# GNN kernel, relational layer: one gathered tile of every 64 fetched row by row by the sync engine, and all landings passed on by GpSimd

### Which function is being tuned?

```python
dst = (3125 * uniform(50000) ** 2.0).astype(int32)      # then sorted; src is in the same order
# relational layer, the second of two
W_rel = einsum('rb,bio->rio', w_comp, weight)            # 64 matrices out of 16 bases
h_all = einsum('ni,rio->nro', x, W_rel)
msg = h_all[src, etypes] * norm
agg = segment_sum(msg, dst, num_segments=N)
out = relu(agg + h_bias + x @ loop_weight)
# here x is the layer's normed input h2; the result is added to x2
```

### Which lines change?

In every round of 64 the tile `j` = 62, 126, 190, 254, 318 and 382 (`BY_SP`) is no longer gathered by GpSimd. The sync engine fetches its 128 rows one by one: it loads four byte offsets at a time from `src_row` into registers and starts a DMA of 512 bytes for each. The six lists of sources are loaded into SBUF and multiplied by 512 on VectorE first. For each such tile but the first it waits until its own earlier rows have landed and until VectorE has finished with the tile that held the place before (`j` - 64). The sync engine no longer counts landings on; GpSimd does, each time for the tile that lies 8 (`LAG`) behind the one that it has just gathered, the sync engine's tiles included and in order. The gathers share 16 semaphores where each place had its own.

```diff
@@ -34,6 +34,7 @@
 I32 = mybir.dt.int32
 I16 = mybir.dt.int16
 U16 = mybir.dt.uint16
+U8 = mybir.dt.uint8
 ALU = mybir.AluOpType
 ACT = mybir.ActivationFunctionType
 AX = mybir.AxisListType
@@ -88,6 +89,9 @@
 BANK_BITS = 3
 GRING = 64
 GSTEP = 4
+LAG, TURNSTILES = 8, 16
+ROW_BYTES = FEAT * 4
+BY_SP = tuple(range(GRING - 2, NT, GRING))
 BATCH = 5
 STARTS = (0, 5, 10, 15, 19, 23, NG)
 NB = len(STARTS) - 1
@@ -337,6 +341,8 @@
             assert at3[0] <= stage_f.shape[1]
             return stage_f[:, at3[0] - n:at3[0]]
 
+        src_row = stage_f[0:1, 0:len(BY_SP) * P].bitcast(I32)
+        h2_bytes = h2_dram.rearrange("n f -> (n f)").bitcast(U8)
         ws_f = carve_stage(S)
         turn_i = carve_stage(TURNS + 1).bitcast(I32)
         turn_f = carve_stage(TURNS + 1)
@@ -422,8 +428,11 @@
         x2_in = sem("x2_in")
         h2_turned = sem("h2_turned")
         h2_copied = sem("h2_copied")
-        g_in = [sem(f"g_in{i}") for i in range(GRING)]
+        g_in = [sem(f"g_in{i}") for i in range(TURNSTILES)]
         gathered = sem("gathered")
+        src_in = sem("src_in")
+        src_scaled = sem("src_scaled")
+        rows_got = sem("rows_got")
         pair_in = sem("pair_in")
         slots2 = sem("slots2")
         pairs2 = sem("pairs2")
@@ -526,19 +535,31 @@
             for b in range(2):
                 sp.wait_ge(h2_st[b], 16 * ((NB + 1 - b) // 2))
             sp.dma_start(h2[:], h2_dram.rearrange("(g p) f -> p g f", p=P)).then_inc(h2_in, 16)
+            for r, j in enumerate(BY_SP):
+                sp.dma_start(src_row[:, r * P:(r + 1) * P],
+                             src[(NT - 1 - j) * P:(NT - j) * P].unsqueeze(0)).then_inc(src_in, 16)
             for b in range(2):
                 sp.wait_ge(x2_st[b], 16 * ((NB + 1 - b) // 2))
             sp.dma_start(x2[:], x2_dram.rearrange("(g p) f -> p g f", p=P)).then_inc(x2_in, 16)
 
 
             sp.addr_align(BLOCK, offset=0, max_nops=0)
-            with sp.Fori(0, NT // GRING) as k:
-                for i in range(GRING):
-                    sp.wait_ge(g_in[i], (k + 1) * 16)
-                    sp.sem_inc(gathered, 1)
-            for i in range(NT % GRING):
-                sp.wait_ge(g_in[i], 16 * (NT // GRING + 1))
-                sp.sem_inc(gathered, 1)
+            sp.wait_ge(src_scaled, 1)
+            freed_at = sp.alloc_register("freed_at")
+            for r, j in enumerate(BY_SP):
+                if r:
+                    sp.wait_ge(rows_got, 16 * P * r)
+                    freed = NT - 1 - (j - GRING)
+                    sp.load(freed_at, tab_tile[0:1, freed:freed + 1])
+                    sp.wait_ge(pair_in, sp.snap(freed_at, min_val=1, max_val=2 * S))
+                    sp.sem_inc(passed, 1)
+                for first in range(0, P, 4):
+                    row_at = [sp.alloc_register(f"row{r}_{first + i}") for i in range(4)]
+                    sp.load(row_at, src_row[:, r * P + first:r * P + first + 4])
+                    for i in range(4):
+                        row = sp.snap(row_at[i], donate=True, min_val=0, max_val=(N - 1) * ROW_BYTES)
+                        sp.dma_start(gring[first + i:first + i + 1, (j + 1) % GRING, :].bitcast(U8),
+                                     h2_bytes[ds(row, ROW_BYTES)].unsqueeze(0)).then_inc(rows_got, 16)
 
 
             for i, (lo, hi) in enumerate(OUT_PARTS):
@@ -659,15 +680,35 @@
             pool.wait_ge(cols_made, 2)
             place = pool.alloc_register("tile_place")
 
+            own = [j for j in range(NT) if j not in BY_SP]
+
+            def turnstile(j):
+
+                nth = own.index(j)
+                return g_in[nth % TURNSTILES], 16 * (nth // TURNSTILES + 1)
+
             def gather(j):
 
+                if j in BY_SP:
+                    return
                 tile = NT - 1 - j
                 pool.indirect_dma_start(out=gring[:, (j + 1) % GRING, :], out_offset=None, in_=h2_dram,
                                         in_offset=bass.IndirectOffsetOnAxis(ap=src_col[:, tile:tile + 1], axis=0)
-                                        ).then_inc(g_in[j % GRING], 16)
+                                        ).then_inc(turnstile(j)[0], 16)
+
+            def pass_on(j):
+
+                if j in BY_SP:
+                    pool.wait_ge(rows_got, 16 * P * (BY_SP.index(j) + 1))
+                else:
+                    pool.wait_ge(*turnstile(j))
+                pool.sem_inc(gathered, 1)
+
 
             for j in range(GRING):
                 gather(j)
+                if j >= LAG:
+                    pass_on(j - LAG)
             for first in range(GRING, NT, GSTEP):
                 last = min(first + GSTEP, NT) - 1
                 freed = NT - 1 - (last - GRING)
@@ -676,6 +717,9 @@
                 pool.sem_inc(passed, 1)
                 for j in range(first, last + 1):
                     gather(j)
+                    pass_on(j - LAG)
+            for j in range(NT - LAG, NT):
+                pass_on(j)
 
 
         @block.vector
@@ -949,6 +993,9 @@
 
 
             step(dve.tensor_copy(ps[:, IOTA_BANK, 0:WIN], iota16[:, 0:WIN]))
+            dve.wait_ge(src_in, 16 * len(BY_SP))
+            step(dve.tensor_scalar(src_row, src_row, float(ROW_BYTES), None, ALU.mult))
+            dve.sem_inc(src_scaled, 1)
             dve.wait_ge(ld_coef, 16)
             pairs = Turn(dve, "pair", NT)
```

### Where does the old version spend its time?

The page is one execution under the profiler, slowest core; times in us unless marked ns, Lnnn a source line. Parts: engine busy times, 40 slices in busy tenths (PEclk is TensorE's granted clock), DMA queues, the critical chain, the costliest instruction groups (busy, mean ns, idle before and its releaser), DMA issues.

```text
span 966.7 us, 27297 instructions
## 1 busy us (share of the span) xinstructions
PE 782.1 (81%) x5970; PEld 583.7 (60%) x5975; DVE 700.6 (72%) x2326; ACT 375.4 (39%) x810; POOL 487.1 (50%) x609
## 2 busy tenths in 40 slices
PE   4687667788769999996189889989888888888877
PEld 3254333345449999995167667667666666655545
DVE  7899999977735544355167777776778878878885
ACT  5654678978930000023054444433433332222100
POOL 2135433320038200101677777777777777777772
PEclk9799999977869999998589999999999999999999
DMA  4133456974420000125922112211111222211113
GB/s 126 32 93 105 126 147 154 158 147 116 114 52 2 2 1 1 34 61 152 320 56 53 53 52 53 53 52 52 54 52 52 55 52 52 54 52 52 53 53 89
DMA packets 64859, 73.38 MB, mean 76 GB/s; under 512 B 12805, under 2 KB 53180, under 8 KB 64670
## 3 DMA queue, kind: packets, MB, share of 16 engines
q1 hardware_dynamic: 48366, 37.31, 15.2%
q0 software_dynamic: 16432, 35.29, 14.2%
HBM read 43.85 MB, written 8.22 MB: 54 GB/s over the span
## 4 chain that ended last, share of the span: by engine, by line
PE 38%; DVE 22%; issue 13%; DVEq 8%; DMA 8%; POOL 7%; ACT 3%; SPq 1%; POOLq 0%; ACTq 0%
PE ps L1207 16%; PE ps L1284 13%; POOL CT L665 7%; DVE ohbuf L825 5%; DVE CT L969 5%; DMA CT<-h_dram,src_col 5%; PE ps L1110 5%; DVE CT L972 3%; DVEq L972 3%; DVE u L825 3%; PE ps L1263 2%; DVEq L128 2%; DMA CT<-stage 2%; DVEq L969 2%; DVE ohbuf L820 2%
## 5 line engine op out<-in xcount | busy, mean ns | idle before, releaser
L665 POOL DMA_INDIRECT CT<-h_dram,src_col x391 | 370.2, 947 | 125.6 <-issue 104.3
L1284 PE MATMUL ps<-CT 128*128 128x256 f32 x1180 | 302.5, 405 | 64.0 <-DVE CT L969 33.0
L1284 PEld LDWEIGHTS ps<-CT 128*128 128x128 f32 x1180 | 203.1, 191 | 157.6 <-issue 140.9
L972 DVE SCALAR_TENSOR_TENSOR CT<-ps,dlP,CT 128x256 f32<-128x256 f32 x580 | 279.7, 482 | 4.4
L969 DVE COPY CT<-CT 128x128 f32 x590 | 147.8, 250 | 123.9 <-PE ps L1284 61.9
L1444 ACT COPY CT<-ps 128x256 f32<-128x256 f32 x200 | 77.7, 388 | 305.3 <-PE ps L1284 302.0
L1110 PE MATMUL ps<-ohbuf 128*128 128x400 bf16 x395 | 105.4, 377 | 36.6 <-DVE ohbuf L825 17.0
L1207 PE MATMUL ps<-u,CT 128*128 128x192 bf16 x1250 | 105.0, 247 | 1.5 <-DVEq L934 0.9
L1207 PEld LDWEIGHTS ps<-u,CT 128*128 128x128 bf16 x1250 | 103.0, 98 | 2.8 <-DVEq L898 1.2
L1382 ACT CAST stage<-ps 128x800 bf16<-128x800 f32 x100 | 82.3, 823 | 52.1 <-PE ps L1110 48.1
L1263 PE MATMUL ps<-CT 128*128 x800 | 95.8, 278 | 6.8 <-ACT CT L1444 4.6
(11 more groups left out here) (187 smaller groups left out, 663.0 us busy)
## 6 DMA issues: line engine op xcount, KB each, us to landing
CT<-stage SPq DMA_DIRECT2D x200, 100.0 KB, 3.3
u<-types_dram POOLq DMA_DIRECT2D x49, 128.0 KB, 3.5
CT<-h_dram,src_col POOLq DMA_INDIRECT x391, 2.5
coef_dram<-coef_out POOLq DMA_DIRECT2D x49, 64.0 KB, 3.7
CT<-coef_dram SPq DMA_DIRECT2D x1, 3048.0 KB, 12.8
out<-CT SPq DMA_DIRECT2D x4, 256.0 KB
ohbuf<-x SPq DMA_DIRECT2D x3, 320.0 KB, 4.4
x_dram<-ohbuf SPq DMA_DIRECT2D x3, 320.0 KB, 2.4
```

The costliest lines, as they stand in the source:

```text
L665: pool.indirect_dma_start(out=gring[:, (j + 1) % GRING, :], out_offset=None, in_=h2_dram, in_offset=bass.IndirectOffsetOnAxis(ap=src_col[: ...
L972: dve.scalar_tensor_tensor(kpair[:, u, :, :], nodes.unsqueeze(1).broadcast_to([P, BASES, WIN]), dl, coef_flat[:, ds(tiles * -BASES + NT * ...
L1284: pe.matmul(ps[:, ds(summed.place(counts[u][0], RING), 1), 0:WIN * BASES], gpair[:, u, :], kpair[:, u, :, :].rearrange("p b d -> p (b d)") ...
```

### How long did it take before?

| | before |
|---|---|
| median of the runs, us | 964.46 |
| span of the profiled execution, us | 966.7 |
| relational part in it, us | about 462 to 966 |
| GpSimd busy over the span | 487.1 us (50%) |
| VectorE busy | 700.6 us (72%) |
| TensorE matmul busy | 782.1 us (81%) |
| indirect DMAs (L665), 391 | 370.2 us busy, 104.3 us of idle time marked issue |
| slot copies (L969), 590 | 147.8 us busy |
| slot coefficients (L972), 580 of them in the loops | 279.7 us busy |

### Did it help?

The kernel now needs 3.3% more time.

The median went from 965.34 us (five runs, 963.79 to 967.37) to 996.04 us (five runs, 995.12 to 1000.09): 1.0328 times the time before, 95% interval 1.0308 to 1.0349. The profiled execution took 993.6 us where the one before took 966.7. These two differ by 26.9 us only, as the one before was longer than its median and the one after the shortest of its kind.

The account below looks back on a forecast made before the run. The prediction took the new chain to bound the kernel: GpSimd, passing tiles on in order, waits for the sync engine's rows. Tile 382 comes 36 us late, 964.5 + 36 giving 1000.5 us; predicted 1000, range 976 to 1034, slower 0.93.

Parts of the forecast that it names:

- GpSimd did not set the pace before: Kernel before: gathers start every 1.25 us without pause, yet VectorE and TensorE lag tens of tiles behind, catching up at the end.
- six gathers fewer: GpSimd's gathers: six less, 7.5 us, were to give almost nothing by themselves.
- passing landings on costs nothing: GpSimd's counting on of landed tiles to VectorE: no cost where a backlog lies.
- available 67 us after VectorE leaves the tile that held its place: Sync engine's tile, begun once VectorE is done with j - 64: 64 us of rows, 67 with the landing.
- the 0.5 us a row: Sync engine's row fetch: an issue plus a quarter of a 0.27 us register load, estimated at 0.5 us.
- VectorE leaves tiles 62, 126 and 190: VectorE's progress, worked back from slot counts: done with these tiles at about 581, 675 and 758 us.
- the pauses end at 648, 742 and 825: Sync engine's tiles land at these times (us), where GpSimd alone would pass them at 629, 707 and 786.
- two full rounds of gathers: GpSimd from 825 us on: two rounds of 63 gathers, 79 us each, until tile 382 is passed on at about 983.
- 36 us after it was wanted before (947): Tile 382, passed on at about 983 us but wanted at about 947: these 36 us were the predicted loss.
- the tail behind it unchanged: After tile 382: the delay goes straight to the end, 964.5 + 36 giving 1000.5 us.
- each 0.1 us a row moves the end by 13 to 19 us: Sensitivity to the sync engine's row time: 0.4 us a row gives 987 us, 0.6 about 1019.
- the loss would be gone if a row took 0.2 us: Strongest way to the other side: at 0.2 us a row GpSimd would hardly stand still, time about 963 us.

### Why was the prediction right?

The main cause of the loss of 31 us is that GpSimd stands idle for 38.6 us, in three pauses, because it passes tiles on to VectorE in order and the sync engine's tile is not there yet. With all row fetches made into a spare tile instead, and GpSimd gathering all 391 tiles and waiting for none of the rows, the loss was gone (966.35 us). The sync engine may start such a tile only when VectorE has left the tile 64 before it, which had the same place in the ring; 128 rows one by one then take 63 us and their landing another 2. The sum by the two traces: the pauses make 38.6 us instead of three ordinary gaps of 0.30, so 37.7 more; six gathers of 1.25 us fewer give back 7.5; that is 30.2. Measured, the stretch from the first gather to the last grew from 487.9 to 518.3 us, by 30.4, and from the last gather to the end it took 16.5 us before and 15.9 after. The medians differ by 30.7 us. The two profiled executions differ by 26.9 only, since gathers began at 462.3 us in the first and at 459.4 in the second; in the traces of the five variations they began anywhere from 457.7 to 461.6 us. With each of the sync engine's tiles fetched by 96 transfers instead of 128 the same sum gives 16.6 us, and there the stretch of gathers grew by 17.3.

- That GpSimd did not set the pace before, although it never paused: right. In the changed kernel it issues 49 gathers from 620 to 700 us instead of 64, and VectorE does 194 instructions there, as before 195. How much six gathers fewer bring with no pause at all was not tried: with each of the sync engine's tiles fetched by 64 transfers of two rows the kernel took 965.97 us, as before, but there 9.7 us of pauses about used up the 7.5 us of gathers saved.
- That passing landings on costs nothing: borne out within the measurement's uncertainty. With GpSimd counting the landings and no fetch by the sync engine the kernel took 966.44 us, 1.0018 times before (0.9999 to 1.0037).
- That the sync engine's tile is available 67 us after VectorE leaves the tile that held its place: measured 65 (580.3 to 645.40, 674.5 to 739.50). That the 0.5 us a row came out so well is partly luck, for its parts were off in opposite directions. The issue of a row was left 0.43 us of it and takes 0.24, with a register move of 0.03. The load of four offsets was priced by GpSimd's load of one value, 0.27 us, and takes 0.56, so 0.14 a row and not 0.07. The other 0.09 are gaps, which had no term. By the Trainium skill, "DMA: Bandwidth & Descriptors", section "Latency and other measured facts", a register load has a floor of about 600 ns. The sync engine's median of 557 ns is near it, but its shortest took 308 and GpSimd's shortest 269, so the measurement decides: it is no floor here.
- That VectorE leaves tiles 62, 126 and 190 at about 581, 675 and 758 us, and that the pauses end at 648, 742 and 825: the sync engine began its tiles 126, 190 and 254 at 580.3, 674.5 and 755.9, and the pauses ended at 645.4, 739.5 and 821.25.
- That two full rounds of gathers follow, so that tile 382 is passed on at 983 us, 36 us after it was wanted before (947), with the tail behind it unchanged: this is the term that was mis-sized. The last nine counts by GpSimd, for tiles 382 to 390, and VectorE's last nine slot copies, one for each of these tiles, after and then before:

```profile
L705 POOLq EVENT_SEMAPHORE  x9: 17/17/17, 970.5 to 981.8; - x9
L1016 DVE COPY CT<-CT x9: 221/224/391, 971.3 to 982.5; 128x128 f32 x9
```

```profile
L969 DVE COPY CT<-CT x9: 218/222/354, 947.7 to 955.7; 128x128 f32 x9
```

  Tile 382 was passed on at 970.5 us, 12.5 earlier than forecast. Some 4 us of that stood already at the third pause; the rest comes from the counts, which run ahead of the gathers: this one came before the last gather (977.7 us), behind which it stands in the program. So VectorE got to tile 382 23.6 us later than before, not 36. But from the first to the last of these nine copies it then took 11.2 us instead of 8.0, with 3.8 us of waits for GpSimd's counts among them, and its last copy came 26.8 us later than before. That lengthening was in no term. The errors partly cancel, so that the forecast of 36 us lies closer to the measured 30.7 than its own step for tile 382 does.
- That each 0.1 us a row moves the end by 13 to 19 us: with 96 transfers a tile instead of 128, worth 0.375 us a row instead of 0.5, the kernel took 982.83 us, 13 us less for 0.125 us; with 64, worth 0.25 us, it took 965.97, a further 17 us less for the same step. The first step is 11 us for each 0.1 us, a little under the forecast slope; the second ends at the time of before.
- That the loss would be gone if a row took 0.2 us: with 64 transfers a tile, worth 0.25 us a row, there was already none.

Two other explanations were ruled out. The 768 small transfers do no harm by themselves: sent to a spare tile for which nobody waits, with GpSimd gathering all 391 tiles, they left the kernel at 966.35 us. And the loss does not go by the number of tiles handed over: with the first three alone it took 997.92 us, against 965.59 for the kernel before on the same chip. Not tried was to let GpSimd gather on while another engine passes the tiles on, so what the order alone costs is not shown. A pause of GpSimd in mid-stage is paid at the end, since after it every further gather still takes its 1.25 us, and the tiles gathered ahead, on which VectorE lived during the pauses, are used up from about 860 us on: from 860 to 950 us it did 181 instructions where it did 234.

The Trainium skill, "Perfetto Trace Analysis", section "DMA Optimizations", advises to balance transfers over the engines that can issue them where descriptor generation is the bottleneck. This trace shows the condition to matter: GpSimd looked busy with issues without a break, but VectorE and TensorE set the pace and caught up with it only at the end.

### What carries over to other kernels?

An engine that never pauses need not be the bound: compare the rate of its consumer in several stretches with the work that each stretch brings; if the consumer's rate does not follow, a backlog lies between them. Where a slow producer shares an ordered ring with a fast one, its latency counts from the moment at which its place comes free, and the fast one stands still at the first tile that isn't there. Write the recurrence down round by round (place free, plus fetch; no sooner than the fast engine's round) before changing it: here it gave the ends of the three pauses to within 4 us, and the run with half as many transfers bore out that fetches in half the time cost nothing. Follow it to the last place of the ring as well, where the forecast here was off most.

### What did the runs show of the hardware?

- A register load from SBUF by the sync engine took 557 ns in the median (308 to 734) for four values; GpSimd's of one value took 274 ns. Whether the number of values or the transfers issued just before it make the difference was not tried.
- A one-row transfer of 512 bytes with its address from a register took 238 ns in the median to issue (237 to 318), much like the four one-row transfers of 320 bytes with a fixed address at the start of the kernel before (236 to 253 ns), and two rows in one took 249 ns.
- GpSimd's semaphore counts ran ahead of its gathers. The count for tile 382, which stands behind the last gather in the program, came at 970.5 us, and that gather started at 977.7; without the sync engine's tiles it was 940.1 and 947.5. When a count had to wait, the gathers behind it soon stood still too: 38.6 us in the three pauses.
- TensorE's granted clock was lower in the part where VectorE waited for tiles: 0.87 from 860 to 950 us, where it was 0.98 before. From 940 to 960 us in the changed kernel it was 0.67, with 36 matmuls in 20 us, while at full level, 1.00, it had 56 from 920 to 940 us before the change. The levels are 2.4 and 1.2 GHz, so 0.67 is a stretch of both. It is not a matter of starving alone: before the change it was 0.91 from 880 to 900 us, with 80 matmuls. The mean slot matmul took 418 ns instead of 405. The waits of VectorE in that part are for GpSimd's counts above all (28.6 us from 860 us on), so the clock is not the main cause; its own share was not measured.

```profile
920.00:940.00 20.00, 11.38 (x36) 7.29 (x35) 11.18 (x36) 1.53 (x4) 15.12 (x17) 0.88 0.21 54
940.00:960.00 20.00, 14.76 (x36) 8.25 (x34) 10.95 (x36) 0.76 (x2) 15.12 (x17) 0.67 0.22 54
```

```profile
920.00:940.00 20.00, 14.91 (x56) 9.17 (x54) 16.02 (x53) 1.53 (x4) 15.13 (x16) 1.00 0.20 53
```

The first two rows are of the kernel after the change and the last of the one before; columns as in the stretches above (matmul, weight load, VectorE, ScalarE and GpSimd busy with their instructions, granted clock, DMA share, GB/s).
